# A ViT block on one core: the softmax exponentials taken from PSUM, one head at a time

### What does this kernel compute?

```python
qkv = x @ qkv_w + qkv_b
q, k, v = jnp.moveaxis(qkv.reshape(b, n, 3, 16, 16), 2, 0)
attn = jnp.einsum('bnhd,bmhd->bhnm', q, k) * 16 ** -0.5
attn = jax.nn.softmax(attn, axis=-1)          # over 64 keys
out = jnp.einsum('bhnm,bmhd->bnhd', attn, v).reshape(b, n, c)
out = out @ proj_w + proj_b
```

### Which lines change?

VectorE still takes the maximum per head. It then multiplies the 16 maxima of each token by -0.25 in place of subtracting them from the 1,024 scores. ScalarE reads the scores from PSUM, one head (64 keys) at a time, scales them by 0.25, adds the negated maximum as a bias for each partition, and writes the exponential to SBUF: 16 instructions for a tile where there was one. TensorE may overwrite the scores only once the exponentials are done, where it waited for the subtraction.

```diff
             def exponentials(g, j):
-                act.wait_ge(s_sub, g * G + (j + 1))
-                act.activation(e[:, j % G], e[:, j % G], ACT.Exp, scale=HD ** -0.5).then_inc(e_done, 1)
+                act.wait_ge(max_negated, g * G + (j + 1))
+                for r in range(4):
+                    for a in range(4):
+                        ins = act.activation(e[:, j % G, 4 * r + a, :], ps_s[:, r, a * 64:a * 64 + 64], ACT.Exp,
+                                             scale=HD ** -0.5, bias=smax[:, j % G, 4 * r + a:4 * r + a + 1])
+                ins.then_inc(e_done, 1)
...
                 dve.wait_ge(max_done, g * G + (j + 1))
-                dve.tensor_tensor(e[:, j4].rearrange("p (g a) m -> p g a m", g=4), s4,
-                                  smax[:, j4, :].rearrange("p (g a) -> p g a", g=4).unsqueeze(3)
-                                  .to_broadcast([P, 4, 4, 64]), ALU.subtract).then_inc(s_sub, 1)
+                dve.tensor_scalar(smax[:, j4, :], smax[:, j4, :], -(HD ** -0.5), None, ALU.mult
+                                  ).then_inc(max_negated, 1)
...
             def scores(g, j):
 
                 pe.wait_ge(qk_done, g * G + (j + 1))
-                at_least(pe, s_sub, g * G + j)
+                at_least(pe, e_done, g * G + j)
```

More of the change, by code:

```diff
@@ L364, in build @@
         s_mm = sem("s_mm")
-        s_sub = sem("s_sub")
+        max_negated = sem("max_negated")
         e_done = sem("e_done")
```

### What does the profiler show before the change?

The page is one execution under the profiler, slowest core; times in us unless marked ns, Lnnn a source line. Parts: engine busy times, 40 slices in busy tenths (PEclk is TensorE's granted clock), DMA queues, the critical chain, the costliest instruction groups (busy, mean ns, idle before and its releaser), DMA issues.

```text
span 1679.4 us, 29133 instructions
## 1 busy us (share of the span) xinstructions
PE 1504.4 (90%) x9148; PEld 1114.1 (66%) x9149; DVE 778.9 (46%) x1923; ACT 528.1 (31%) x1282; POOL 851.4 (51%) x1121
## 2 busy tenths in 40 slices
PE   5899999967999999999999999729999999999990
PEld 4788888845888887888788888615555554554550
DVE  4777777723365555555565545712222222222220
ACT  1455555532233322233333332203222222222220
POOL 4444444404324444444444435336777777777772
PEclk9899999988999999999999999859999999999995
DMA  9522222205000001000000000143444444444447
GB/s 350 191 89 91 87 87 93 76 28 215 13 19 20 20 20 21 20 20 20 21 20 20 13 14 14 41 104 64 74 73 74 73 72 73 74 72 70 72 74 116
DMA packets 84874, 113.74 MB, mean 68 GB/s; under 512 B 14593, under 2 KB 66434, under 8 KB 84546
## 3 DMA queue, kind: packets, MB, share of 16 engines
q0 software_dynamic: 36000, 42.36, 15.7%
q1 hardware_dynamic: 44194, 66.24, 12.8%
q10 hardware_dynamic: 4608, 4.20, 0.7%
HBM read 76.06 MB, written 40.90 MB: 70 GB/s over the span
## 4 chain that ended last, share of the span: by engine, by line
PE 56%; issue 13%; POOL 12%; DMA 9%; ACT 4%; SPq 3%; DVE 1%; POOLq 1%; DVEq 0%; ACTq 0%
PE ps L1474 20%; PE ps L1481 13%; DMA odd_out<-work,add_rows 6%; POOL work L810 6%; PE ps L1362 5%; PE ps L1515 3%; PE ps L1381 3%; ACT expert_d L858 2%; POOL odd_out L826 2%; PE ps L1391 2%; PE ps L1427 2%; POOL out L826 2%; PE ps L1606 2%; DMA recs_dram<-recs 1%; PE ps L1467 1%
## 5 line engine op out<-in xcount | busy, mean ns | idle before, releaser
L1606 PE MATMUL ps<-expert_gu,work 128*128 x576 | 287.8, 623 | 12.9 <-issue 6.2
L1606 PEld LDWEIGHTS ps<-expert_gu,work 128*128 128x128 f32 x576 | 98.5, 191 | 131.3 <-issue 131.3
L1329 DVE TENSOR_TENSOR work<-work,ps 128x256 f32<-128x256 f32 x144 | 60.7, 421 | 268.9 <-ACT work L965 268.9
L701 POOL TENSOR_TENSOR b_var<-b_mv,eps_col 128x2 f32<-128x2 f32 x48 | 9.5, 199 | 335.1 <-DVE b_mv L1104 254.9
L810 POOL DMA_INDIRECT work<-xm_dram,gather_rows x144 | 142.0, 986 | 70.8 <-PE ps L1622 35.5
L965 ACT ACTIVATE work<-ps 128x256 f32<-128x256 f32 x144 | 55.2, 383 | 377.5 <-PE ps L1606 377.5
L1630 PE MATMUL ps<-expert_d,work 128*128 x576 | 154.5, 391 | 17.6 <-ACT work L970 12.7
L768 POOL DMA_INDIRECT recs_dram<-recs x128 | 131.7, 1029 | 55.2 <-issue 46.6
L826 POOL DMA_INDIRECT out<-work,add_rows x72 | 115.0, 1597 | 48.1 <-POOL add_rows L798 28.9
L1337 DVE TENSOR_SCALAR work<-ps,slot_w 128x256 f32<-128x256 f32 x144 | 69.7, 484 | 122.9 <-PE ps L1630 122.9
L826 POOL DMA_INDIRECT odd_out<-work,add_rows x72 | 113.8, 1581 | 22.6 <-issue 22.6
(11 more groups left out here) (203 smaller groups left out, 2774.9 us busy)
## 6 DMA issues: line engine op xcount, KB each, us to landing
expert_gu<-in_x SPq DMA_DIRECT2D x32, 384.0 KB, 3.2
expert_gu<-in_xT SPq DMA_DIRECT2D x32, 384.0 KB, 3.7
expert_gu<-in_expert_gu SPq DMA_DIRECT2D x1, 8192.0 KB, 26.2
odd_out<-zeros SPq DMA_DIRECT2D x1, 4224.0 KB, 20.6
h_dram<-work ACTq DMA_DIRECT2D x32, 128.0 KB, 1.7
work<-h_dram SPq DMA_DIRECT2D x32, 128.0 KB, 2.8
xm_dram<-work SPq DMA_DIRECT2D x32, 128.0 KB, 2.4
out<-work SPq DMA_DIRECT2D x32, 128.0 KB, 2.5
```

The source lines that it names most:

```text
L1329: dve.tensor_tensor(hid[:, j % G, :], act_g[:, j % G, :], ps[:, b, FE:2 * FE], ALU.mult).then_inc(d_read["gu"], 1)
L1606: ins = pe.matmul(ps[:, b, :], xgT[:, j % G, k, :], expert_gu[:, bass.ds(e_of, 1), k, :].rearrange("p e n -> p (e n)"), start=(k == 0), st ...
```

### How long did it take before?

| What | Value |
|---|---|
| Median of 3 runs | 1678.86 us (1675.52 to 1683.06) |
| The profiled execution: its own time, its span | 1681.12 us, 1679.4 us |
| TensorE busy, whole span | 1504.4 us (90%) |
| VectorE busy, whole span | 778.9 us (46%) |
| ScalarE busy, whole span | 528.1 us (31%) |
| From 160 to 200 us: TensorE, VectorE, ScalarE busy | 38.52, 28.84, 22.69 us of 40 |
| Granted TensorE clock from 160 to 200 us | 1.00 of full speed |
| VectorE's reciprocal of 128x16 (L1067), mean of one | 258 ns |

### What happened to the run time?

Change in run time: +1.2%.

| | Before | After |
|---|---|---|
| Median | 1677.19 us (4 runs) | 1697.88 us (4 runs, 1696.0 to 1699.04) |
| Profiled execution: time, span | 1681.12, 1679.4 us | 1696.0, 1694.3 us |
| Whole span: VectorE, ScalarE, TensorE busy | 778.9, 528.1, 1504.4 us | 743.2, 598.6, 1509.8 us |

The ratio is 1.0123, with a 95% interval of 1.0101 to 1.0145: slower, by about 20.7 us. VectorE has 36 us less to do and ScalarE 70 us more. Neither number is the loss: the loss is what the longer exponentials do to one step of the pipeline, times the number of steps. A step is the time from one tile's group of exponentials to the next tile's.

A forecast was written before the change was run, and what follows sets the result against it. The prediction took the first stage's step of 10.04 us as bound by TensorE, hanging on ScalarE's key copies behind the exponentials; 32 steps x 0.75 us add 24 us, giving 1703 us, range 1684 to 1738.

The forecast's parts named there:

- The length of the exponentials: ScalarE, first stage: 16 exponentials of 64 columns at 0.20 us plus 0.09 for bias, 3.3 us, perhaps 4.0.
- The way to the other side: ScalarE: exponentials overlap to 0.15 us each, 2.4 us in all, end 0.35 us later within slack; 1674 us; no separate chance.
- The negated maximum: Ahead of the exponentials: a product of 16 columns, put at 0.2 us, replaces the subtraction of 1.22 us.
- The end of the exponentials: ScalarE, each first-stage step: the exponentials end about 212.2 in the trace, 1.2 to 1.3 us later than before.
- The slack and the step: ScalarE's 0.64 us wait for queries_keys absorbs part; each step about 0.65 us longer, 0.9 if the pitch is higher.
- The path: First stage: late exponentials delay ScalarE's key copies, through them TensorE's values (already 0.37 us late), heads_out and next scores.
- The later release of the scores: TensorE's scores: their later wait for the exponentials costs nothing, since those end long before.
- VectorE's lighter load: VectorE: the 1.0 us saved a tile is not on the path.
- The sum: First stage: 32 steps x 0.75 us give 24 us, so 1703 us.

### Why was the prediction right?

The forecast was 1703 us, slower; measured were 1697.88 us against 1677.19. The way in which the time is lost was right: longer exponentials, less a slack, in every step. The length of the exponentials came out right by luck, and the wait on TensorE was only half of the path.

**What made the kernel slower.** In the first stage ScalarE's exponentials of a tile take 3.38 us in 16 instructions with a bias operand each, where one of 1,024 columns took 1.06, and that outweighs the 1.22 us subtraction that VectorE no longer does. They end 1.27 us later in the step (one tile's exponentials to the next tile's). 0.71 us of this is slack, and the step of 10.04 us becomes 10.60, because the delay comes round: ScalarE's copies for TensorE are made behind the exponentials, TensorE does project, values and the next scores in order, and the next exponentials wait for those scores. The two runs that undo the cause show it: with 4 exponentials of 256 columns, and all else of the change kept, they took 1.57 us, the step 10.04 us and the kernel 1678.69 us against 1678.06 before; with 16 but without the bias operand they took 1.97 us, the step 10.05 us and the kernel 1677.96 against 1674.82.

**The length of the exponentials** was forecast as 3.3 us and measured as 3.38, but by two errors that cancel, which is luck. The forecast took a start of 137 ns and 0.96 ns a column out of two recorded durations, 383 ns of a copy of 256 columns that runs alone and 629 ns, the mean of copies of 512 that run in overlapping pairs (two take 1.11 us, so the second starts about 0.48 us after the first). And it said that the bias adds little. In a row, from PSUM and without a bias, one of 64 columns starts every (1.97 - 0.30) / 15 = 0.111 us, not 0.20; and the bias adds 0.201 - 0.111 = 0.090 us to each, 1.4 us to 16. The way to the other side that the prediction named, starts only 0.15 us apart and a delay hidden by the slack, is what happens without the bias, with 0.111 us; the gain in time that it expected from this did not come (1677.96 us against 1674.82). The Trainium skill, page "ScalarE: Activation LUTs", section "What ACT_TABLE_LOAD costs", states that each pointer operand adds about 93 ns to an ACTIVATE; the 0.090 us from start to start here agrees with it, while the mean of one record grew by 62 ns (from 300 to 362).

**The negated maximum** was put at 0.2 us, and takes 0.17. **The end of the exponentials** was put 1.2 to 1.3 us later: 1.27.

**The slack and the step.** The forecast was 0.64 us of slack and a step 0.65 to 0.9 us longer; it was 0.71 us and 0.56 us. Counted against the kernel before, the exponentials ended 0.54 us earlier (four instructions) or 0.14 earlier (no bias) and the step was 10.04 and 10.05 us; 1.27 us later, 10.60; 1.39 us later (the kernel before with its exponential cut in 16 from SBUF), 10.70. All four fit a slack of 0.7 us past which each 0.1 us of delay costs 0.1 us a step; no run ended them between 0 and 1.27 us later, so the bend itself is worked out and not measured.

**The path** was named by half. The forecast led the delay through ScalarE's key copies, which free the PSUM bank that values needs, to values. The trace after shows TensorE waiting elsewhere, 0.73 us at project for what o_turned writes. Both hold the step: with project moved out of the way it stayed at 10.60 us and values waited 0.47 us; with the product of values moved into the free half of a score bank it stayed at 10.60 us and project waited 0.73 us; with both it fell to 10.25 us (one step in four 10.35 to 10.52) and the time to 1687.99 us against 1674.82.

**What was said to cost or bring nothing.** The later release of the scores costs nothing: they start 4.95 us after the exponentials end. VectorE's lighter load, 36 us over the span, brings nothing of itself: with four wide exponentials it was all there and the kernel took the time of before (ratio 0.999, 0.9967 to 1.0012). What counts of it is the subtraction's 1.22 us ahead of the exponentials, against 0.17 now, and that is already in the 1.27 us by which they end later.

**The sum** took 0.75 us times 32 steps, 24 us. In the trace 27 steady steps cost 15.4 us, 0.57 each; the fill gives 2.9 back, and drain and tail cost 8.6, with the granted clock below full speed in part of it in both kernels: 21.1 us, where the medians differ by 20.7. So the steady steps were put too high, and the other five steps, 3.75 us in the forecast, cost 8.6 - 2.9 = 5.7; the two misses partly cancel. How much of the 8.6 is the clock was not separated.

### What carries over to other kernels?

Taking a pass off one engine (VectorE) by cutting an instruction of another (ScalarE) into many is paid in the second engine's starts, and in the operands of each: price a row of small instructions from how far apart they start, not from the mean of one, and count the bias. Then ask how much later the group ends in its step and how much slack there is behind it; only what is over the slack counts, and it counts in every step. When a trace names one wait, take it away alone before you call it the cause: here two engine waits behind the same late event were equally late, and removing either left the step at 10.60 us.

### What did the runs show of the hardware that was not expected?

- Exponentials of 64 columns in a row, without a bias, start closer together when they read PSUM (16 in 1.97 us with a mean of 300 ns, so 0.111 us) than when they read and write SBUF in place (16 in 2.45 us with a mean of 241 ns, so 0.147 us), though the record of one is longer from PSUM. The Trainium skill, page "ScalarE: Activation LUTs", section "What ACT_TABLE_LOAD costs", states 186 ns and 0.833 ns a column for an ACTIVATE with immediate scale and bias, and about 93 ns of overlap when one follows another; the estimate worked out from these is 186 + 53 - 93 = 146 ns from start to start. The SBUF run agrees with it; from PSUM the starts were closer than that, and the measurement decides.
- The recorded duration of a ScalarE instruction can grow without its costing more. By shape, 100 to 400 us, the four key copies in the kernel after, in the kernel before, and in the kernel before with its exponential cut in 16:

```profile
L858 ACT ACTIVATE expert_d<-ps,kb_par,head_parity 128x128 f32<-128x128 f32 x104 | 43.0, 619 | 0.0
...
L858 ACT ACTIVATE expert_d<-ps,kb_par,head_parity 128x128 f32<-128x128 f32 x104 | 39.2, 471 | 0.0
...
L858 ACT ACTIVATE expert_d<-ps,kb_par,head_parity 128x128 f32<-128x128 f32 x104 | 38.9, 461 | 0.0
```

  Their mean went from 471 to 619 ns with the change, yet the next group started 1.40 us after them (208.58 to 209.98) and 1.37 before. A row of 16 ahead of them is not enough for it: it was 461 ns behind the 16 from SBUF, and 482 ns behind the 16 from PSUM without a bias. Why it grew stays open.
